# Two output products instead of one between a tile and its routed product

### What is the reference?

```python
x = x + _L0_xattn_ref(_layernorm(x, axis=-1), ctx_1024, ctx_1024, ...)   # x: (32, 100, 512), ctx: (32, 722, 512)
x = x + _L0_ffn_ref(_layernorm(x, axis=-1), W, b, logits, u)

def _L0_xattn_ref(q, k, v, ...):      # 8 heads of 128
    f_q, f_k, f_v = (proj(q), proj(k), proj(v))
    dots = jnp.einsum('hqnd,hqmd->hqnm', f_q, f_k)
    ...
    mixed = cw * cosine_sim + vw * cov_component + ww * var_component
    out = jnp.einsum('hqnm,hqmd->hqnd', mixed, f_v)
    ...
    return out @ w_out.T + b_out

def _L0_ffn_ref(x, W, b, logits, u):
    gumbel = -jnp.log(-jnp.log(u))
    idx = jnp.argmax(jax.nn.log_softmax(logits) + gumbel)
    return jnp.einsum('btd,de->bte', x, W[idx]) + b[idx]      # one of 8 matrices of 512 x 512
```

### Which lines change?

The routed product of tile i - 2 instead of tile i - 1 follows the output product of tile i. `yTh` and `yTl` get two buffers each, so a turn waits for the routed product two tiles back. After the last output product come the routed products of tiles 22, 23 and 24; the turn of the last tile on TensorE stands between the high and the low part of product 23. The last tile's sum goes to `resb` (where its rows with the bias stood) instead of `x1`, so it doesn't wait for the finish of tile 22, and the finish and the store of tile 22 move behind the last step.

```diff
-        yTh = cv.f16(DIM).rearrange("p (c n) -> p c n", c=CH)
-        yTl = cv.f16(DIM).rearrange("p (c n) -> p c n", c=CH)
+        yTh0 = cv.f16(DIM).rearrange("p (c n) -> p c n", c=CH)
+        yTl0 = cv.f16(DIM).rearrange("p (c n) -> p c n", c=CH)
...
+        cv.at = at_qs
+        yTh = (yTh0, cv.f16(DIM).rearrange("p (c n) -> p c n", c=CH))
+        yTl = (yTl0, cv.f16(DIM).rearrange("p (c n) -> p c n", c=CH))
+        assert cv.at <= at_qs + H * MC // 2
+        LAG = 2
...
+        def sum_of(i, k):
+
+            return resb[:, k, :] if i == QT - 1 else x1[:, k, :]
...
                 def routed_turn(i):
 
-                    wait(sp, b_f, i)
+                    wait(sp, b_f, i - 1)
                     sp.wait_ge(b_hi, i + 1)
-                    sp.dma_start_transpose(out=yTh, in_=yh).then_inc(b_thh, 16)
+                    sp.dma_start_transpose(out=yTh[i % 2], in_=yh).then_inc(b_thh, 16)
...
@@ TensorE, out_routed(i, k) @@
                     for c in range(CH):
-                        nc.tensor.matmul(FF[k][:, :], yTh[:, c, :], fh[:, c, :], start=(c == 0), stop=False, skip_group_check=True)
-                        nc.tensor.matmul(FF[k][:, :], yTh[:, c, :], fl[:, c, :], start=False, stop=False, skip_group_check=True)
+                        nc.tensor.matmul(FF[k][:, :], yTh[k][:, c, :], fh[:, c, :], start=(c == 0), stop=False, skip_group_check=True)
+                        nc.tensor.matmul(FF[k][:, :], yTh[k][:, c, :], fl[:, c, :], start=False, stop=False, skip_group_check=True)
+                    if i == QT - 2:
+                        out_turn(QT - 1, 1 - k)
...
@@ TensorE, out_step(i, k, groups) @@
-                    if has(i - 1):
-                        out_routed(i - 1, 1 - k)
+                    if has(i - LAG):
+                        out_routed(i - LAG, k)
                 over_out_tiles(out_step)
-                out_turn(QT - 1, (QT - 1) % 2)
+                out_routed(QT - 2, (QT - 2) % 2)
                 out_routed(QT - 1, (QT - 1) % 2)
...
@@ ScalarE @@
                 def out_high_turned(i):
                     act.wait_ge(b_xT, 1)
-                    act.wait_ge(b_f, i)
-                    nc.scalar.activation(yTh, chunks(B_XT, P), ACT.Copy).then_inc(b_hi, 1)
+                    act.wait_ge(b_f, i - 1)
+                    nc.scalar.activation(yTh[i % 2], chunks(B_XT, P), ACT.Copy).then_inc(b_hi, 1)
...
-                    if has(i - 2):
+                    if has(i - 2) and i < QT - 1:
                         out_store(i - 2, k)
...
                 out_high_turned(QT - 1)
+                out_store(QT - 3, (QT - 3) % 2)
                 out_store(QT - 2, (QT - 2) % 2)
                 out_store(QT - 1, (QT - 1) % 2)
...
@@ VectorE @@
                     dve.wait_ge(b_resb, i + 1)
-                    wait(dve, b_x2, i - 1)
-                    nc.vector.scalar_tensor_tensor(out=x1[:, k, :], in0=OO[k][:, :], scalar=col(O_INV), in1=resb[:, k, :],
+                    if i < QT - 1:
+                        wait(dve, b_x2, i - 1)
+                    nc.vector.scalar_tensor_tensor(out=sum_of(i, k), in0=OO[k][:, :], scalar=col(O_INV), in1=resb[:, k, :],
                                                    op0=ALU.mult, op1=ALU.add).then_inc(b_x1, 1)
...
-                    if has(i - 2):
+                    if has(i - 2) and i < QT - 1:
                         out_finish(i - 2, k)
                     out_residual(i, k)
...
                 over_out_tiles(out_step)
+                out_finish(QT - 3, (QT - 3) % 2)
                 out_low_turned(QT - 1)
```

More of the change, by code:

```diff
@@ L588, in routed_turn @@
                 def routed_turn(i):
-                    wait(sp, b_f, i)
+                    wait(sp, b_f, i - 1)
                     sp.wait_ge(b_hi, i + 1)
-                    sp.dma_start_transpose(out=yTh, in_=yh).then_inc(b_thh, 16)
+                    sp.dma_start_transpose(out=yTh[i % 2], in_=yh).then_inc(b_thh, 16)
                     sp.wait_ge(b_lo, i + 1)
-                    sp.dma_start_transpose(out=yTl, in_=yl).then_inc(b_thl, 16)
+                    sp.dma_start_transpose(out=yTl[i % 2], in_=yl).then_inc(b_thl, 16)
                 def stack_rank_rows(g):
@@ L970, in out_routed @@
                     for c in range(CH):
-                        last = nc.tensor.matmul(FF[k][:, :], yTl[:, c, :], fh[:, c, :], start=False, stop=(c == CH - 1), skip_group_check=True)
+                        last = nc.tensor.matmul(FF[k][:, :], yTl[k][:, c, :], fh[:, c, :], start=False, stop=(c == CH - 1), skip_group_check=True)
                     last.then_inc(b_f, 1)
@@ L1316, in out_normalise @@
                     act.wait_ge(const_ready, 2)
-                    nc.scalar.activation(xh[:, k, 0:DIM - 1], x1[:, k, 0:DIM - 1], ACT.Identity, bias=aff[:, k, 1:2],
+                    nc.scalar.activation(xh[:, k, 0:DIM - 1], sum_of(i, k)[:, 0:DIM - 1], ACT.Identity, bias=aff[:, k, 1:2],
                                          scale=aff[:, k, 0:1]).then_inc(b_xhat, 1)
@@ L1664, in out_moments @@
                     dve.wait_ge(b_x1, i + 1)
-                    nc.vector.bn_stats(bst[:, k, :], x1[:, k, :]).then_inc(x_bn, 1)
+                    nc.vector.bn_stats(bst[:, k, :], sum_of(i, k)).then_inc(x_bn, 1)
                     dve.wait_ge(x_bn, QT + NKT + i + 1)
@@ L1680, in out_low_turned @@
                     dve.wait_ge(b_hi, i + 1)
-                    nc.vector.tensor_tensor(yTl, chunks(B_XT, P), yTh, ALU.subtract).then_inc(b_lo, 1)
+                    nc.vector.tensor_tensor(yTl[i % 2], chunks(B_XT, P), yTh[i % 2], ALU.subtract).then_inc(b_lo, 1)
                 def out_finish(i, k):
@@ L1686, in out_finish @@
                         dve.wait_ge(b_st[k], (i - k) * 8)
-                    nc.vector.scalar_tensor_tensor(out=x2[:, k, :], in0=FF[k][:, :], scalar=col(F_INV), in1=x1[:, k, :],
+                    nc.vector.scalar_tensor_tensor(out=x2[:, k, :], in0=FF[k][:, :], scalar=col(F_INV), in1=sum_of(i, k),
                                                    op0=ALU.mult, op1=ALU.add).then_inc(b_x2, 1)
```

### What did one profiled run look like?

How to read it: one execution, slowest core, us unless ns; L and a number is a source line. 1 busy time by engine, 2 the same in 40 slices (tenths; PEclk the granted TensorE clock), 3 DMA queues, 4 the chain that set the end, 5 groups by cost and what they waited for, 6 DMA issues and landing times.

```text
span 1659.6 us, 38675 instructions
## 1 busy us (share of the span) xinstructions
PE 1619.2 (98%) x11031; PEld 905.4 (55%) x11031; DVE 1349.1 (81%) x5383; ACT 1220.0 (74%) x3492; POOL 1140.6 (69%) x3048
## 2 busy tenths in 40 slices
PE   4998999999999999999999999999999999999998
PEld 2665545555555555555555555555555565544443
DVE  7997888898888888988888888888889888744454
ACT  5787767787888888888888888888888888522222
POOL 5777757877787777877877777778777777522221
PEclk9999999999999999999999999999999999999999
DMA  5432323333333333333333333334333332033333
GB/s 171 106 77 64 77 58 78 77 81 78 79 85 78 81 82 83 81 81 79 85 81 84 78 83 84 80 78 87 81 80 85 78 84 68 21 105 103 96 96 83
DMA packets 292068, 137.48 MB, mean 83 GB/s; under 512 B 255522, under 2 KB 256445, under 8 KB 291856
## 3 DMA queue, kind: packets, MB, share of 16 engines
q1 hardware_dynamic: 288108, 128.19, 34.2%
q10 hardware_dynamic: 3748, 6.82, 1.2%
HBM read 67.16 MB, written 6.55 MB: 44 GB/s over the span
## 4 chain that ended last, share of the span: by engine, by line
PE 91%; DVE 3%; POOL 2%; DMA 1%; ACT 1%; issue 1%; SPq 1%; POOLq 0%; ACTq 0%; DVEq 0%
PE bank L234 23%; PE bank L235 23%; PE bank L236 23%; PE bank L918 5%; PE bank L920 5%; PE bank L934 2%; PE bank L854 2%; PE bank L964 1%; PE bank L971 1%; PE bank L965 1%; DMA scratch<-scratch 1%; PE bank L1118 1%; PE bank L947 1%; PE bank L949 1%; PE bank L948 1%
## 5 line engine op out<-in xcount | busy, mean ns | idle before, releaser
L234 PE MATMUL bank<-wh,scratch 128*128 128x512 f16 (+1 forms) x1656 | 629.5, 380 | 3.6 <-DVE scratch L1624 2.3
L235 PE MATMUL bank<-wl,scratch 128*128 128x512 f16 (+1 forms) x1656 | 629.2, 380 | 0.0
L236 PE MATMUL bank<-wh,scratch 128*128 128x512 f16 (+1 forms) x1656 | 628.9, 380 | 0.0
L1274 ACT ACTIVATE scratch<-bank,rc 128x128 f16<-128x128 f32 (+2 forms) x1456 | 395.1, 382 | 67.1 <-DVE rc L1616 44.6
L1624 DVE SCALAR_TENSOR_TENSOR scratch<-bank,rc,scratch 128x128 f16<-128x128 f32 (+2 forms) x1456 | 389.5, 341 | 41.3 <-ACT scratch L1274 41.3
L248 DVE BATCH_NORM_STATS2 hb<-bank 128x6 f32<-128x128 f32 (+1 forms) x1656 | 345.7, 276 | 13.1 <-PE bank L236 10.3
L236 PEld LDWEIGHTS bank<-wh,scratch 128*128 128x128 f16 (+1 forms) x1656 | 165.4, 100 | 193.5 <-issue 2.0
L234 PEld LDWEIGHTS bank<-wh,scratch 128*128 128x128 f16 (+1 forms) x1656 | 165.3, 100 | 158.4 <-DMA scratch<-scratch 6.0
L235 PEld LDWEIGHTS bank<-wl,scratch 128*128 128x128 f16 (+1 forms) x1656 | 165.4, 100 | 152.4 <-issue 2.1
L654 POOL TENSOR_TENSOR scratch<-xh,scratch 128x512 f16<-128x512 f32 (+1 forms) x182 | 210.2, 1155 | 19.7 <-ACT scratch L1250 19.7
L918 PE MATMUL bank<-scratch 128*128 128x132 f16 (+3 forms) x1616 | 204.5, 220 | 2.6 <-POOL scratch L676 2.1
(11 more groups left out here) (277 smaller groups left out, 2759.9 us busy)
## 6 DMA issues: line engine op xcount, KB each, us to landing
scratch<-in_ctx_dram SPq DMA_DIRECT2D x181, 256.0 KB, 2.9
scratch<-in_x_dram SPq DMA_DIRECT2D x50, 256.0 KB, 3.0
scratch<-scratch SPq DMA_TRANSPOSE x462, 2.4
out_dram<-scratch ACTq DMA_DIRECT2D x25, 256.0 KB, 2.4
qu<-in_L_xattn_w_in_dram SPq DMA_DIRECT2D x4, 512.0 KB, 7.6
qu<-in_L_xattn_w_out_dram SPq DMA_DIRECT2D x1, 2048.0 KB, 11.5
qu<-in_L_ffn_W_dram SPq DMA_DIRECT2D x1, 1024.0 KB
scratch<-scratch SPq DMA_DIRECT2D x24, 32.0 KB, 1.9
```

The source lines that it names most:

```text
L234: nc.tensor.matmul(bank[0:n, :], hi, w_hi, start=start, stop=False, skip_group_check=True)
L235: nc.tensor.matmul(bank[0:n, :], hi, w_lo, start=False, stop=False, skip_group_check=True)
L236: return nc.tensor.matmul(bank[0:n, :], lo, w_hi, start=False, stop=stop, skip_group_check=True)
L1274: last = nc.scalar.activation(kh[0:n, k, h, 2:RC], bank[0:n, n_h * D:n_h * D + D], ACT.Copy, scale=rc[0:n, k, h:h + 1])
```

### How fast was the old version?

| what | value |
|---|---|
| median of 3 runs | 1663.47 us (1662.07 to 1663.56) |
| the profiled execution's own time | 1661.31 us |
| its span | 1659.6 us, granted TensorE clock 0.999 |
| TensorE matmuls (PE) busy | 1619.2 us, 98% |
| VectorE (DVE) busy | 1349.1 us, 81% |
| ScalarE (ACT) busy | 1220.0 us, 74% |
| GpSimd (POOL) busy | 1140.6 us, 69% |
| chain that ended last | PE 91%, DVE 3%, POOL 2%, DMA 1%, ACT 1% |

### What was expected?

TensorE was taken to bound the last stage, so only its standing time could be won: 1.0 + 1.7 + 0.1 = 2.8 us off 1663.47, or 1660.6, stated as 1660.5 us, range 1658.6 to 1662.3.

### Faster or slower?

The edit hardly moved the run time (-0.26%).

The kernel with the change takes 1659.30 us (median of 22 runs, 1657.55 to 1661.98) against 1663.92 us of the kernel before (22 runs): ratio 0.9974, 95% interval 0.9968 to 0.9979. By this ratio it is 4.3 us off, between 3.5 and 5.3; the two medians lie 4.6 us apart. A second comparison gave 0.9974 again (0.9964 to 0.9985).

A forecast was written before the change was run, and what follows sets the result against it.

The forecast's parts named there:

- The start: Last stage's start: the 2.47 us wait before the second routed product goes, waiting for tile 4's ratios returns part; 1.0 us won.
- The steady part: Tiles between the last stage's start and end: TensorE hardly waits, so at most 0.3 us of small waits go.
- The rival that vector work: Each step of the last stage: delayed vector work makes TensorE wait 0.2 us per tile, giving 1665.7 us; slower had 0.03.
- The end: Around the last tile's turn: TensorE's 0.88 and 0.78 us waits are covered; last routed product and sum come 1.7 us earlier.

### Why was the prediction right, and where it was off?

**Outcome.** Forecast were 1660.5 us and 2.8 us off, with 0.59 on "within 0.2%" and 0.38 on "faster by over 0.2%". Measured were 1659.3 us (ratio 0.9974, interval 0.9968 to 0.9979, 4.3 us off): inside the range of 1658.6 to 1662.3, but on the side that had been given the lesser chance.

**Main cause.** TensorE bounds the last stage, its work is unchanged, and what the change takes away is time in which it stood: 1.5 us at the start of the stage and 2.0 us at its end. From the stage's first matmul to the start of the last sum the traces show 211.81 us before and 208.27 after, and 208.34 in a second trace of the changed kernel. Each part was timed alone: with the changed order only up to tile 12 and the old end the kernel took 1660.38 us (ratio 0.9989), with the old order up to tile 11 and the changed end 1659.91 (0.9985), and the product of the two ratios is 0.9974, the whole change's. The profiled stretches of these two kernels were cut by 0.8 and 0.45 us only; longer waits in the first (0.7 us together) and half the clock for a while in the second (1.7 us) account for what is missing from 3.5.

**The start: right in kind, too small in size.** The step said that the wait of 2.47 us for the turned halves of tile 1 goes, and that part of it comes back before the ratios of tile 4, whose GpSimd work stands behind a load; 1.0 us would be left. The wait for those ratios did come (0.76 us lost), and 0.41 us before the first routed product, for VectorE's low halves of the last keys' product, which the step had not named; 1.54 us were left. The mis-sized term is the time at which the ratios are ready: forecast at 1468.39, which is 23.82 us after the stage's first matmul, measured 23.35. The load was issued 18.62 us after that matmul in both traces, and GpSimd went on 3.62 us later before, and 3.15 us later after the change. The four traces with the changed start and the load in its old place fall into two pairs: with the whole change the ratios were ready at 23.35 and 23.41, with the old end or the last sum in its old place at 23.77 and 23.74, since the load was issued 19.1 us after the first matmul instead of 18.6. In that second pair the start gained 1.1 us, near the forecast. So this term scatters by half a microsecond, and no run shows why the load was issued later in two of the traces, nor why it took 0.5 us longer before the change. That the load's place in the queue sets it is shown: with the load issued ahead of nine small copies, which hold the queue for 5.65 us, the turn of the ratios waited for nothing, and the stretch fell to 207.48 us.

**The steady part: right.** At most 0.3 us had been given to it, 0.1 entered the sum; less than 0.1 us came. The rival that vector work, now waiting for a routed product in each step, would delay turns and loads until TensorE waits 0.2 us per tile did not occur: the only waits that the changed kernel records on TensorE in the last stage are the two at its start, 0.6 and 0.2 us.

**The end: right in kind, 0.26 us too small.** The last routed product was to start 1.7 us earlier; from the start of routed product 23 to the last sum it is 5.89 us instead of 7.85, so 1.96 us. TensorE loses 0.08 us around the last turn, where it had lost 2.05. The mis-sized term is that loss: the forecast took the idle times that the trace lists before the turn and after it, 0.88 and 0.78 us, and an idle time is counted from the modelled end of the matmul before it (in the first case 0.38 us after its start, where the next could start after 0.216); by distances of starts the two losses are 1.04 and 1.01 us. The reason named, that the last tile's sum no longer waits for an older tile, is shown by the kernel in which it does wait: TensorE stood 2.63 us before the turn, and the kernel took 1662.35 us, ratio 0.9998. The second routed product behind the last output product is only worth having because the sum got a place of its own.

**What the sum left out: the clock behind a wait.** The prediction priced a wait at its length. In one trace (the changed end alone, old start) the wait of 2.4 us was followed, 1.3 us after its end, by nine matmuls at a granted clock of half, 3.63 us instead of 1.94; in the trace of the kernel before the same wait was followed by full clock. A mean granted clock of 0.997 or 0.998 stands in 18 of 69 runs of kernels with a wait of some 2.4 us or more in the last stage and in none of 59 without. So a removed wait may be worth more than its length, beside the 3.5 us of the stretch. How much is not settled: with the old wait filled by spare matmuls the kernel took 1661.96 us against 1662.29, 0.3 us less, and the interval of that ratio (0.9986 to 1.0005) includes no difference at all. The whole change lay 4.0 us under that filled kernel (medians 1657.95 and 1661.96), 0.7 us more than the stretches differ (211.63 and 208.34), though that kernel has no such wait; so what goes beyond the stretch can't be put down to a clock fall at this wait. Nor does the whole difference demand more: 3.5 us is the lower edge of the measured interval of 3.5 to 5.3.

### What carries over to other kernels?

Where one engine is the bound, follow a removed wait to the next thing that the engine wants in its new order: here a load queued behind nine small copies took back part of what a deeper lag had won, and issuing it first returned 0.8 us of it in the trace. A deeper lag puts more work behind the last product, and that pays only if the last tile's own chain doesn't hang on the lagged work; one free buffer for the last sum decided here between 4.3 us gained and nothing that could be measured. An idle time in a trace understates what an engine loses where its instructions overlap (here by some 0.2 us at each wait); the distance of starts gives it. And compare a stage from its own first instruction, since whole spans of single runs differ by more than such a change is worth.

### What did the runs show of the hardware?

A wait of some 2.4 us on TensorE was followed by half the granted clock in some executions and not in others. In the last stage it was in one trace of three: behind 2.36 us in the kernel with the changed end alone, but not behind 2.47 us in the kernel before, nor behind 2.63 us in the kernel with the last sum in its old place. The fall cost 1.7 us, two thirds of the wait again. Every kernel here also waits 2.1 to 2.4 us near 234 us of its span, far ahead of the change. In the trace of the kernel before and in the second trace of the changed one half the clock followed at once, behind 2.33 and 2.17 us; in the other six it did not, though two of them waited 2.41 and 2.44. So the length of the wait alone doesn't decide it. First two rows of the kernel before, then one of the changed kernel:

```profile
234.37 0.59 PE L234 MATMUL bank<-wh,scratch 128*128 128x512 f16 x1 [2.33 <-DVE scratch L1624]
234.76 0.63 PE L235 MATMUL bank<-wl,scratch 128*128 128x512 f16 x1
...
234.19 0.38 PE L234 MATMUL bank<-wh,scratch 128*128 128x512 f16 x1 [2.41 <-DVE scratch L1636]
```

The Trainium skill (TensorE: Matmul & The Clock Gate, section "What's actually happening") names two states of the clock gate, 1.2 and 2.4 GHz; the traces agree, with 0.50 in the windows that lie wholly in a fall:

```profile
394.00:396.00 2.00, 2.00 (x6) 0.63 (x5) 1.06 (x5) 0.21 (x1) 1.16 (x5) 0.50 0.43 87
```

This row is of the changed kernel, in an earlier stage, where TensorE had not stood idle: ahead of it lay a stretch of very short matmuls, 46 of them in one microsecond. The kernels with the last sum in its old place, with the load issued ahead of the copies and with the old wait filled show a fall in the same ten microseconds; the kernel before, the kernels with the change at the start or at the end alone and the second trace of the changed kernel don't, with the same short matmuls. No run shows what decides it. These falls are a part of why one and the same kernel's runs lie some 4 us apart: of the kernel before, those at 1.000, 0.999 and 0.997 to 0.998 have medians of 1660.9, 1662.0 and 1663.9 us.
